# Adaptive-LayerNorm transformer block on eight cores: V's banks copied twice by ScalarE, the low part of V computed by GpSimd from SBUF, orders rewritten

### What does this kernel compute?

```python
# x (1, 1024, 512); 32 query heads, 8 key/value heads of 128; weights are 4-bit integers with a scale per 128 rows
mod = (_silu(c) @ wmod).reshape(1, 6, 1, -1)
sa, ca, ga, sb, cb, gb = (mod[:, i] for i in range(6))
ga = (2 * (ga >= 0) - 1) * jnp.maximum(jnp.abs(ga), 0.25)      # gb the same
h = _layernorm(x) * (1 + ca) + sa
# attention on h
q, k, v = (h @ ((qw - 8) * repeat(scales, 128)) for each of q, k, v)
q, k = rope(q), rope(k)
attn = softmax(where(causal, q @ k.T / sqrt(128), min))
x = x + ga * ((attn @ v) @ ((qw_o - 8) * repeat(scales_o, 128)))
h = _layernorm(x) * (1 + cb) + sb
x = x + gb * ((_silu(h @ W_gate.T) * (h @ W_up.T)) @ W_down.T)
```

### What was edited?

ScalarE copies each V bank twice: as a whole, in float32, into v_whole, and rounded into v_hi. v_whole lies in the same SBUF space as v_lo. GpSimd subtracts v_hi from v_whole into v_lo, in place. A V bank is free for its next use when ScalarE's second copy is done, where it was free when VectorE's subtraction was done. The step lists of all engines, the order of the loads among them, are rewritten; those of the last part for the compute engines are left out here.

```diff
--- before.py
+++ after.py
@@ -62,46 +62,46 @@
 
 
 
-TENSOR_START = ("scale0 scale1 scale2 scale3 shift H0 H1 H2 H3 K0 H4 H5 K1 H6 H7 K2 K3 V0 K4 Q0 Q1 Q2 K5 Q3 K6 K7 KS0 "
-                "V1 V2 QT KS1 V3")
-TENSOR_PERIOD = ("Q0 S0 K0 S1 Q1 K1 K2 Q2 K3 PV S2 K4 O0 K5 K6 K7 T0 O1 S3 Q3 T1 O2 KS0 V0 O3 T2 V1 T3 MOD0 QT V2 KS1 "
-                 "T4 T5 MOD1 R V3")
-VECTOR_START = ("sums0 root0 weigh0 weigh1 tokens0 bias0 weigh2 weigh3 mod sums1 h_high0 h_low0 root1 h_high1 h_low1 "
-                "h_high2 bias1 h_high3 tokens1 wv_scale h_low2 h_low3 wv_low k_sum1 h_high4 h_high5 h_high6 k_sum2 "
-                "h_low4 h_low5 h_high7 h_low6 h_low7 k_sum3 hq_low v_low0 q_scale0 q_scale1 q_scale2 k_sum5 "
-                "k_turn_low0 q_scale3 k_sum6 k_sum7 k_add0 q_rope k_turn_low1 v_low1 k_add1 q_low v_low2 picks v_low3")
-VECTOR_PERIOD = ("q_scale0 min0 min1 q_scale1 k_sum1 k_sum2 k_sum3 q_scale2 ctx_low min2 o_scale0 k_sum5 k_sum6 "
-                 "turn_low0 k_sum7 o_scale1 k_turn_low0 q_scale3 min3 turn_low1 o_scale2 k_add0 k_turn_low1 q_rope "
-                 "v_low0 o_scale3 turn_low2 v_low1 turn_low3 v_low2 mod_copy0 v_low3 q_low k_add1 turn_low4 recip "
-                 "turn_low5 mod_copy1")
-SCALAR_START = ("silu root0 tokens0 turn_ident h_z0 root1 h_z1 h_z2 wv_cast h_z3 cast_wk tokens1 k_start0 wv_high h_z4 "
-                "h_z5 h_z6 cast_q0 cast_q1 h_z7 v_high0 hq_high k_start1 cast_q2 cast_q3 k_turn_high0 next_q0 next_wk "
-                "v_high1 next_q1 k_turn_high1 q_high v_high2 k_high0 k_high1 next_q2 next_q3 v_high3")
-SCALAR_PERIOD = ("wv_cast k_start0 exp0 wv_high exp1 cast_o0 ctx_high cast_q0 k_start1 cast_o1 exp2 turn_high0 "
-                 "k_turn_high0 cast_o2 cast_o3 turn_high1 cast_q1 cast_wk k_turn_high1 cast_q2 k_high0 v_high0 "
-                 "turn_high2 exp3 v_high1 turn_high3 q_high turn_high4 v_high2 turn_high5 cast_q3 v_high3 k_high1")
-POOL_START = "zero_acc ones k_sine0 k_rotate0 q_add1 q_add2 q_add3 k_sine1 zero_hi k_rotate1 k_low0 zero_lo k_low1"
-POOL_PERIOD = ("wv_scale q_add1 wv_low k_sine0 k_rotate0 o_add0 q_add2 o_add1 k_sine1 q_add3 spread k_rotate1 k_low0 "
-               "o_add2 o_add3 k_low1")
-SYNC_START = ("x0 ident wmod0 c wmod1 wmod2 wmod3 x1 s_k masks wk wv int5 int1 k_tables int4 sq3 int2 int0 q_tables "
-              "next_wk int7 next_wv int3 int6 next_sq3 so0")
-SYNC_PERIOD = "mod0 int0 wk int6 int3 sq3 mod1 int2 int1 so0 int7 int4 wv int5"
-
...
+TENSOR_START = ("scale0 scale1 scale2 scale3 shift H0 H1 H2 H3 K0 K1 H4 H5 K2 H6 H7 K3 V0 K4 Q0 Q1 K5 Q2 Q3 K6 K7 KS0 "
+TENSOR_PERIOD = ("Q0 S0 K0 S1 Q1 Q2 K1 K2 K3 PV S2 K4 O0 K5 K6 K7 T0 O1 S3 Q3 O2 T1 KS0 V0 O3 T2 V1 T3 MOD0 QT T4 KS1 "
+VECTOR_START = ("weigh0 sums0 weigh1 weigh2 weigh3 root0 bias0 mod tokens0 sums1 root1 h_high0 bias1 h_high1 h_high2 "
+VECTOR_PERIOD = ("q_scale0 q_scale1 min0 min1 k_sum1 q_scale2 k_sum2 k_sum3 ctx_low min2 o_scale0 k_sum5 k_sum6 "
+SCALAR_START = ("silu root0 tokens0 turn_ident h_z0 root1 h_z1 h_z2 tokens1 wv_cast cast_wk h_z3 cast_q0 wv_high "
+SCALAR_PERIOD = ("k_start0 wv_cast cast_o0 exp0 exp1 wv_high ctx_high cast_o1 k_start1 cast_o2 exp2 turn_high0 cast_q0 "
+POOL_START = ("zero_acc ones k_sine0 k_rotate0 q_add1 v_low0 q_add2 q_add3 zero_hi zero_lo k_sine1 k_rotate1 k_low0 "
+POOL_PERIOD = ("wv_scale q_add1 k_sine0 wv_low k_rotate0 o_add0 q_add2 o_add1 k_sine1 q_add3 spread k_low0 k_rotate1 "
+SYNC_START = ("wmod0 x0 c wmod1 wmod2 ident wmod3 x1 s_k masks wk wv int5 int1 int4 k_tables sq3 int7 q_tables next_wv "
+SYNC_PERIOD = "int7 wk mod0 int2 mod1 int6 int0 sq3 int1 so0 int3 int4 int5 wv"
+
                "last_o_scale2 last_o_scale3 last_sum0 last_sum1 last_sum2 n2_sums mod_copy2 centre n2_root second_norm "
-               "cast_gu0 mod_copy3 cast_gu1 h2_low cast_gu2 product0 gate4 cast_down0 cast_gu3 product1 cast_gu4 "
-               "product2 cast_gu5 gate5 product3 mid_low0 cast_down1 mid_low1 mid_low2 product4 cast_down2 cast_gu6 "
-               "mid_low3 cast_down3 product5 gate6 mid_low4 cast_down4 product6 cast_down5 mid_low5 cast_down6 "
-               "mid_low6 gate7 final")
...
-SYNC_LAST = "last_so int1 raw0 x_own int2 mod2 raw1 mod3 raw2 raw3 raw4 int3 raw5 raw6 int0"
+               "cast_gu0 cast_gu1 h2_low mod_copy3 gate4 cast_down0 cast_gu2 product0 cast_gu3 product1 cast_gu4 "
+               "cast_down1 gate5 cast_gu5 mid_low0 product2 mid_low1 mid_low2 cast_gu6 cast_down2 product3 product4 "
+               "cast_down3 mid_low3 cast_down4 product5 mid_low4 product6 cast_down5 mid_low5 cast_down6 mid_low6 "
+               "gate6 gate7 final")
...
+SYNC_LAST = "last_so int1 int0 x_own raw0 int3 raw1 mod2 mod3 int2 raw2 raw3 raw4 raw5 raw6"
 
 V_START, V_COUNTS = 4, (2, 2, 2, 2, 2, 2, 0, 0)
 
@@ -204,9 +204,12 @@
         wmod1, z_start, mod_rows = places(("wmod1", [P, KT, 2 * H], F32), ("z_start", [P, KT, QB], F32),
                                           ("mod_rows", [P, H], F32))
         (raw_in_v,) = places(("raw_in_v", [P, STEPS - RAW_IN_H, 3 * QB * 2], F16))
-        v_hi0, v_lo0 = sbuf("v_hi0", [P, BLOCKS, PAIR], F32R), sbuf("v_lo0", [P, BLOCKS, PAIR], F32R)
-        v_hi1, v_lo1 = sbuf("v_hi1", [P, BLOCKS, PAIR], F32R), sbuf("v_lo1", [P, BLOCKS, PAIR], F32R)
-        v_hi, v_lo = (v_hi0, v_hi1), (v_lo0, v_lo1)
+        v_hi0 = sbuf("v_hi0", [P, BLOCKS, PAIR], F32R)
+        (v_whole0,) = places(("v_whole0", [P, BLOCKS, PAIR], F32))
+        v_lo0, v_hi1 = sbuf("v_lo0", [P, BLOCKS, PAIR], F32R), sbuf("v_hi1", [P, BLOCKS, PAIR], F32R)
+        (v_whole1,) = places(("v_whole1", [P, BLOCKS, PAIR], F32))
+        v_lo1 = sbuf("v_lo1", [P, BLOCKS, PAIR], F32R)
+        v_hi, v_lo, v_whole = (v_hi0, v_hi1), (v_lo0, v_lo1), (v_whole0, v_whole1)
         x_all, xn = places(("x_all", [P, BLOCKS, H], F32), ("xn", [P, BLOCKS, H], F32))
         w_gu, w_down = places(("w_gu", [P, 3, KT, QB], F32R), ("w_down", [P, 2, CT, H], F32R))
         pT_hi = sbuf("pT_hi", [P, QTILES, BLOCKS, P], F32R)
@@ -284,7 +287,7 @@
         k_first, k_summed, k_sined, k_cosed, k_roped, k_hi_done, k_lo_done = (
             sem(n) for n in ("k_first", "k_summed", "k_sined", "k_cosed", "k_roped", "k_hi_done", "k_lo_done"))
         k_turn_hi_done, k_turn_lo_done = sem("k_turn_hi_done"), sem("k_turn_lo_done")
-        v_hi_done, v_lo_done = sem("v_hi_done"), sem("v_lo_done")
+        v_copied, v_hi_done, v_lo_done = sem("v_copied"), sem("v_hi_done"), sem("v_lo_done")
         q_scaled, q_added, q_roped, q_hi_done, q_lo_done = (
             sem(n) for n in ("q_scaled", "q_added", "q_roped", "q_hi_done", "q_lo_done"))
         min_ready, exp_done, picks_ready, sums_spread_done, token_sums_ready, recip_ready = (
@@ -543,9 +546,18 @@
                     pool.wait_ge(o_added, n)
                 pool.tensor_tensor(acc[:, :], acc[:, :], o_scaled[:, n % 2, :], ALU.add).then_inc(o_added, 1)
 
+            def v_low(p, u):
+                pool.wait_ge(v_copied, VUNITS * p + u + 1)
+                pool.wait_ge(v_hi_done, VUNITS * p + u + 1)
+                at = slice(2 * u, 2 * u + 2)
+                pool.tensor_tensor(v_lo[p % 2][:, at, :], v_whole[p % 2][:, at, :], f32(v_hi[p % 2][:, at, :]), ALU.subtract)\
+                    .then_inc(v_lo_done, 1)
+
             for step, n in steps(POOL_START):
                 if step == "ones":
                     pool.memset(ones[:, :], 1.0).then_inc(ones_ready, 1)
+                elif step == "v_low" and n < V_START:
+                    v_low(*v_units(-1)[n])
                 elif step == "zero_acc":
                     pool.memset(acc[:, :], 0.0).then_inc(zeroed, 1)
                 elif step == "zero_hi":
@@ -567,7 +579,10 @@
                 elif step == "q_add":
                     q_add(0, n)
             for g in range(NKV - 1):
+                vs = v_units(g)
                 for step, n in steps(POOL_PERIOD):
+                    if step == "v_low" and n < len(vs):
+                        v_low(*vs[n])
                     if step == "spread":
                         spread(g)
                     elif step == "o_add" and g:
@@ -660,6 +675,7 @@
                 wait_ring(act, ("V", p, u))
                 if p >= 2:
                     act.wait_ge(ctx_ready, 2 * (p - 1))
+                act.copy(v_whole[p % 2][:, 2 * u:2 * u + 2, :].rearrange("p b n -> p (b n)"), bank(("V", p, u))).then_inc(v_copied, 1)
                 act.copy(v_hi[p % 2][:, 2 * u:2 * u + 2, :].rearrange("p b n -> p (b n)"), bank(("V", p, u))).then_inc(v_hi_done, 1)
 
             def q_high(g):
@@ -849,12 +865,6 @@
                 dve.wait_ge(k_turn_hi_done, NB * g + b + 1)
                 dve.tensor_tensor(k_turn_lo[:, :], k_turn[:, :], f32(k_turn_hi[:, :]), ALU.subtract).then_inc(k_turn_lo_done, 1)
 
-            def v_low(p, u):
-                dve.wait_ge(v_hi_done, VUNITS * p + u + 1)
-                at = slice(2 * u, 2 * u + 2)
```

(42 more changed lines are left out.)

### What does the profiler show before the change?

One profiled execution on the slowest core, in us unless ns is written; L12 is line 12 of the kernel. 1 busy time (PEld: TensorE's weight loads), 2 busy tenths in 40 slices (PEclk: granted clock), 3 DMA queues, 4 the chain that ended last, 5 costly groups with the idle time before them and its releaser, 6 DMA issues.

```text
span 292.2 us, 4646 instructions; the slowest of 8 cores (288.0 to 292.2 us)
## 1 busy us (share of the span) xinstructions
PE 259.8 (89%) x1454; PEld 211.7 (72%) x1454; DVE 234.0 (80%) x410; ACT 169.6 (58%) x318; POOL 156.9 (54%) x129
## 2 busy tenths in 40 slices
PE   0495979889999999999999999999998987879994
PEld 0493958668788887978888797888874674625872
DVE  0669999599969987996997899699789668288675
ACT  1238664767737777773777778377464465335621
POOL 1000085794548699684959969486756605940000
PEclk9999999999999999999999999999999999999999
DMA  6999759925355734767473476257535258999000
GB/s 140 333 310 246 226 147 164 318 103 175 117 195 169 283 110 144 244 216 212 159 297 102 144 250 220 76 180 284 195 98 214 66 222 248 283 337 383 8 2 36
DMA packets 20056, 55.93 MB, mean 191 GB/s; under 512 B 2240, under 2 KB 2752, under 8 KB 17984
## 3 DMA queue, kind: packets, MB, share of 16 engines
q1 hardware_dynamic: 20032, 55.63, 59.6%
HBM read 55.36 MB, written 0.26 MB: 190 GB/s over the span
## 4 chain that ended last, share of the span: by engine, by line
PE 67%; DMA 14%; DVE 10%; ACT 3%; issue 3%; SPq 2%; DVEq 0%; ACTq 0%
DMA wmod_late<-in_wmod 6%; PE ps L1262 6%; DMA s_q<-in_sq 5%; PE ps L1356 5%; PE ps L1263 5%; PE ps L1323 4%; PE ps L1286 4%; PE ps L1321 4%; PE ps L1322 4%; PE ps L1287 4%; PE ps L1394 4%; PE ps L1377 3%; PE ps L1375 3%; PE ps L1376 3%; DMA c_col<-in_c 3%
## 5 line engine op out<-in xcount | busy, mean ns | idle before, releaser
L544 POOL TENSOR_TENSOR acc<-acc,o_scaled 128x512 f32<-128x512 f32 x28 | 38.5, 1374 | 27.5 <-DVE o_scaled L923 26.6
L524 POOL TENSOR_TENSOR k_turn<-k_raw,sinT 128x512 f32<-128x512 f32 x16 | 20.7, 1295 | 42.2 <-DVE k_raw L839 40.6
L839 DVE SCALAR_TENSOR_TENSOR k_raw<-ps,s_k,k_raw 128x512 f32<-128x512 f32 x48 | 35.8, 746 | 2.3
L1321 PE MATMUL ps<-wv_hi,hT_hi 128*128 128x256 f32 x128 | 36.8, 287 | 0.0
L1323 PE MATMUL ps<-wv_hi,hT_lo 128*128 128x256 f32 x128 | 36.2, 283 | 0.0
L1322 PE MATMUL ps<-wv_lo,hT_hi 128*128 128x256 f32 x128 | 36.1, 282 | 0.0
L686 ACT CAST pT_hi<-ps 128x512 fp32r<-128x512 f32 (+1 forms) x48 | 24.0, 517 | 15.5 <-PE ps L1356 15.0
L1286 PE MATMUL ps<-hT_hi,wk 128*128 128x512 f32 x64 | 27.6, 431 | 4.5 <-ACT wk L630 3.4
L678 ACT ACTIVATE probs<-ps,neg_max 128x256 f32<-128x256 f32 (+3 forms) x32 | 25.4, 794 | 5.6 <-DVE neg_max L898 5.4
L908 DVE TENSOR_TENSOR pT_lo<-ps,pT_hi 128x512 fp32r<-128x512 f32 (+1 forms) x48 | 28.1, 590 | 0.4 <-ACT pT_hi L686 0.3
L898 DVE TENSOR_REDUCE neg_max<-ps 128x1 f32<-128x256 f32 (+3 forms) x32 | 25.4, 816 | 0.8 <-PE ps L1347 0.7
(11 more groups left out here) (155 smaller groups left out, 745.0 us busy)
## 6 DMA issues: line engine op xcount, KB each, us to landing
w_int<-in_wq SPq DMA_DIRECT2D x32, 256.0 KB, 5.3
s_q<-in_sq SPq DMA_DIRECT2D x8, 1024.0 KB, 7.1
w_int<-in_wo SPq DMA_DIRECT2D x32, 256.0 KB, 3.5
s_o<-in_so SPq DMA_DIRECT2D x7, 1024.0 KB, 5.2
raw_in_h<-in_ffn SPq DMA_DIRECT2D x5, 768.0 KB, 17.9
x_all<-in_x SPq DMA_DIRECT2D x2, 1024.0 KB, 10.8
wmod<-in_wmod SPq DMA_DIRECT2D x4, 512.0 KB, 9.5
wk_int<-in_wk SPq DMA_DIRECT2D x8, 256.0 KB, 3.7
```

What stands on the lines that cost most here:

```text
L544: pool.tensor_tensor(acc[:, :], acc[:, :], o_scaled[:, n % 2, :], ALU.add).then_inc(o_added, 1)
L839: dve.scalar_tensor_tensor(out=k_raw[:, b, :], in0=bank(("K", g, n)), scalar=s_k[:, g, kt:kt + 1], in1=k_raw[:, b, :], op0=ALU.mult, op1=A ...
L1321: pe.matmul(to, hT_hi[:, kt, t], wv_hi[:, kt, :], start=(kt == 0), stop=False)
```

### How fast was the old version?

| | |
|---|---|
| time, median of 3 runs | 294.12 us (293.94 to 295.6) |
| the profiled execution's own time | 294.01 us |
| its span, slowest of 8 cores | 292.2 us (cores from 288.0 to 292.2) |
| TensorE matmuls busy | 259.8 us (89%) |
| VectorE busy | 234.0 us (80%), 410 instructions |
| ScalarE busy | 169.6 us (58%), 318 instructions |
| GpSimd busy | 156.9 us (54%), 129 instructions |
| DMA | 55.93 MB, mean 191 GB/s |
| chain that ended last | PE 67%, DMA 14%, DVE 10%, ACT 3%, issue 3% |

### What did the forecast say?

The prediction took TensorE to set the pace in the middle, and the s_q load to lie on the chain at the start. From 294.1 us it took 0.5 and 1.5 us, giving 292.1 us, range 288.5 to 295.8 us.

### Did it help?

Change in run time: +3.6%.

The kernel after takes 304.62 us (median of 4 runs, 303.38 to 305.63) against 294.49 us for the kernel before (median of 4): a ratio of 1.0358, 95% interval 1.0315 to 1.0400. It is 10.1 us slower. The forecast was 292.1 us, in a range of 288.5 to 295.8 us. Times and ratios from here on leave out runs in the chip's slower state, in which the cores of one half show a lower granted clock.

What follows compares the result with a forecast made beforehand.

Steps and rivals of the forecast that it cites:

- TensorE sets the pace in the middle, so what VectorE loses there is worth almost nothing: Middle, 105 to 135 us: TensorE busy 29.85 of 30 us, VectorE 4.35 us of slack; VectorE's relief alone worth almost nothing.
- The sizes of the moved work: VectorE loses 16 subtractions of 0.688 us; ScalarE gains 16 copies of about 0.583 us, GpSimd 16 subtractions of about 1.287 us.
- the pricing of 20.6 us on GpSimd at zero in the sum: GpSimd's 16 added subtractions, 20.6 us in all, had no term in the sum 294.1 - 0.5 - 1.5.
- The other side: GpSimd at 93% delays K steps by 1 us in each of three periods and the end, 297 us; slower by over 1%: 0.16.
- The late-results mechanism: Periods with V's weight work: in-order waits on loaded GpSimd delay the K steps behind them, 1 us in each of three periods.
- The forecast gain of 1.5 us at the start: Up to 56.5 us: four subtractions (2.8 us) leave VectorE, next s_q is released about 0.7 us sooner and moves ahead in the queue.
- The gain of 0.5 us from the sooner release of V's banks: Periods: two ScalarE copies replace copy plus VectorE's subtraction, 0.13 us sooner, at most 0.8 us in six periods; counted 0.5 us.
- At the end: Late modulation load: one more 256 KB integer tile ahead, at most 1.5 us, perhaps won back by the rewritten orders; counted 0.

### Why was the prediction wrong?

**The main cause of the measured outcome.** In two of the seven periods one VectorE instruction, a subtraction of two SBUF tensors (k_turn_lo, the low part of the turned K) that TensorE waits for, took 3.1 us and not 0.7. It was held until GpSimd's unbroken run of instructions ended. VectorE began it 0.05 to 0.12 us before one GpSimd instruction of the run ended, and lost to the next. TensorE stood idle for 2.0 us each time, and on about half of the cores its clock then ran at the half level for most of the next 4 us. The two periods took 29.4 and 28.0 us on the slowest core, where they had taken 25.5 and 25.4: 6.5 of the 9.4 us between the two profiled spans. With two GpSimd additions of the run cut to one column in just these two periods, all waits and orders unchanged, the instruction took 0.68 us, the periods 25.7 us on all cores, and the kernel 297.43 us against 304.62 us; against the kernel before that is 1.0161 where the change gave 1.0358. This part of the loss, 5.8 of 10.5 us, is shown by a run. Of the rest, the means over the eight cores put 1.65 us into period 0, 1.3 us ahead of the first turned Q, 0.7 us into period 6 and 0.7 us into periods 1, 3 and 5 together, and 1.0 us was won back behind the last turned Q; the causes of these are not shown.

**"TensorE sets the pace in the middle, so what VectorE loses there is worth almost nothing": the conclusion held, the reading behind it was too wide.** VectorE was relieved of 11.0 us of V work and nothing got faster. TensorE's busy share of 99.5% (29.85 of 30 us) was read as if nothing could slow it. But it says that TensorE hardly waited, not that there was slack in what feeds it. The step from VectorE's subtraction to TensorE's next step on K had next to none: 2.45 us of delay became 2.0 us of wait.

**The sizes of the moved work were right.** GpSimd's subtractions took 1.296 us each (1.287 forecast), ScalarE's copies 0.586 us (0.583 forecast).

**The step that failed** is the pricing of 20.6 us on GpSimd at zero in the sum, because GpSimd had been busy 24.78 of 30 us and so was not full. The other side was named as late K steps behind GpSimd, at 1 us in each of three periods and 1 us at the end, "for 297 us" (those 4 us make 298.1 us on 294.1, or 296.1 us on the forecast of 292.1). The right engine was named, and the mechanism that cost most was not: it is not that GpSimd's results come late (the product that the held instruction reads had been written at 111.92 us, 4.8 us before it began), but that VectorE's instruction with two SBUF operands met GpSimd's run where it used to meet a gap of 0.53 us, and lost. The trace of the kernel before had the sign. This instruction took 0.68 to 0.76 us in most places, but 1.75 us once in period 0, and TensorE waited 0.55 us for it. In period 2, where VectorE was first, GpSimd's addition took 1.68 us, not its usual 1.31:

```profile
65.03 1.75 DVE L850 TENSOR_TENSOR k_turn_lo<-k_turn,k_turn_hi 128x512 fp32r<-128x512 f32 x1
```

Here a duration that varies by a factor of 2.6 at equal shape was a wait for the other engine, and none of the program's waits shows it.

The Trainium skill, SBUF — State Buffer, section "SBUF: two separate sides", states that VectorE with two SBUF inputs and GpSimd share one pair of ports as an exclusive lock, and that the one that starts first keeps it for the whole instruction. The trace agrees on who is held: the VectorE instruction with a PSUM operand right ahead of it, beside the same run, kept its 0.74 us. In 16 places of the kernel after it agrees on how long as well: VectorE got in where one GpSimd instruction ended. In the 15 long ones it differs: on the slowest core the wait of VectorE went past the end of two GpSimd instructions (116.80 and 118.05 us) and to the end of the third, 119.28 us, and the measurement decides. Before the change it was GpSimd that was held by about 0.4 us at this point, since VectorE had got there first.

**The late-results mechanism is real too,** as far as a trace can tell; no run isolates it. With the V change put alone into the old orders the kernel took 306.03 us (ratio 1.0351). Only two of the 16 instructions took 2.2 us there, the others 1.0 us. But V's weights were scaled later, ScalarE waited up to 4.7 us in its list for them, and TensorE 1.5 us in each of two periods for a context that ScalarE rounds behind that wait; these periods took 27.6 us. The price of 1 us for a period was less than half of the 2.15 us measured (27.6 - 25.45), and period 0 took 26.93 us on the mean of the cores, 4.3 us more.

**The rewritten orders were counted as a gain of 1.5 us and no cost.** With the V work left on VectorE they alone took 302.90 us (ratio 1.0249). The losses don't add: 3.5% and 2.5% alone, 3.6% together. On the mean of the cores 3.6 us of the orders' cost lie in period 0 and 1.2 to 1.3 us in each of periods 2 and 4. In period 2 the trace shows GpSimd idle for 2.4 us ahead of a K step that ScalarE makes later; which entries of the lists cost the time was not tried.

**The forecast gain of 1.5 us at the start did not come.** It rested on four V subtractions in a stretch from 40 to 50 us in which VectorE was busy 9.86 of 10 us; in the trace only one of the four lies in it (49.45 us; the others begin at 37.76, 51.62 and 55.09 us). The chain of waits of the kernel before ran for 13.79 us through a load of Q's scales; in the kernel after no such piece is on it. But from 39.7 to 45 us the chain now runs through GpSimd's Q additions, which have a V subtraction of 1.28 us among them, and TensorE waits 1.59 us for the Q that they feed. The first turned Q is rounded at 50.58 us, where it was 49.75 (means of the cores 50.92 and 49.61). The V subtraction on GpSimd is not needed for this loss: with the orders alone the mean was 50.78 us. Which step makes Q late is not shown.

**The gain of 0.5 us from the sooner release of V's banks** can't be seen: the periods without a held instruction take 25.7 us, not 25.4. (By its own terms the release is 0.12 us sooner, 0.583 + 0.70 - 1.17, not 0.13.) TensorE's waits for V's low part (3.6 us over six of its weight loads before) are gone from the list of waits, and the periods are no shorter.

**At the end** nothing was counted, and nothing was lost: behind the last turned Q the cores took 65.4 us on the mean before and 64.5 us after (65.6 and 66.6 us on the two slowest). With the old order of the last loads put back the kernel took 309.35 us.

### What carries over to other kernels?

Before work goes to GpSimd from VectorE, list VectorE's instructions with two SBUF operands that others wait for, and look at what GpSimd does at those moments. Its unbroken run there can become the price, and it is paid on VectorE even if GpSimd is far from full; whether it is paid is not settled by the run alone, as with one addition moved 14 of 16 such instructions beside an unbroken run were not held. An engine that is busy all the time has no wait in the profile, and so the profile doesn't show how little slack stands behind it; after a stall of 2 us on TensorE, its clock can add 1.45 us more. And lists that are tuned together are tried together: here the V change cost 3.5% alone, the orders 2.5%, and both together 3.6%. And compare more cores than the slowest: the slowest one before had a period 0 of 24.83 us, which hid what the change cost in that period (22.15 to 24.3 us on most cores).

### What did the runs show of the hardware?

VectorE's instruction on two SBUF tensors began beside GpSimd's run and ended 0.54 us (run ended at 119.28 us) and 0.55 us (119.82 us) after the end of that run, in two kernels whose runs differed by one instruction; it took 3.13 and 1.94 us. GpSimd's instructions in a run start 0.02 to 0.1 us before the one ahead has ended by the profile. But VectorE does not always lose: in the second of these kernels, with its run just as unbroken, 14 of the 16 instructions in the same two periods got in where a GpSimd instruction ended (0.68 to 0.74 us), and GpSimd's next one, usually 1.3 us, took 1.73 to 1.78 us. What decides is left open. In the kernel after, the 16 that arrived 0.04 to 0.12 us before such an end all lost to the next instruction, and 15 of them to the one behind it too. With those two cut to one column, 16 that arrived 0.05 to 0.09 us before it all got in. And in other kernels single ones that arrived 0.16 to 0.46 us before it lost. The granted clock of TensorE fell to the half level (1.2 GHz) right behind a stall of 2 us in 8 of 15 cases and stayed full in the other 7, on different cores in the same period of the same execution; a period where it fell is 1.45 us longer.
